# Two column-tiled products of eight, third and sixth, moved to fourth and fifth

## The diff under test

In both loops the products that are written as four column tiles are k = 3 and k = 4, not k = 2 and k = 5. The start flag stays on k = 0 and the stop flag and the semaphore on k = 7.

```diff
@@ latent
                 for k in range(8):
                     if k % 4 == 0:
                         e.wait_ge(ld_xt[c % 2][k // 4], 16 * (c // 2 + 1))
-                    if k in (2, 5):
+                    if k in (3, 4):
                         mm_cols(lambda p: bank(0, 0, 512, p, 32), lambda p: tl(o_wkv + 128 * k + p, 32),
                                 xt(c, k, 0, 512))
```

## The program it belongs to

```python
# x: (4, 4096, 1024), all float32; H=16 heads of HD=64, ROPE=32, LAT=128
xn = layernorm(x)
q  = rms_norm(heads(xn @ Wq))            # 64 wide, only the first 32 enter the scores
kv = xn @ Wkv                            # the latent, 128 wide
k  = rms_norm(heads(kv @ Wk));  v = heads(kv @ Wv)      # 32 wide
probs = softmax(causal(q[..., :32] @ k.T / sqrt(64)))
attn  = pad(probs @ v) @ Wo
ffn   = mx_quantize(xn) @ mx_quantize(weight).T + bias   # blocks of 32, a 6-bit grid
out = x + attn + ffn
```

## The kernel as it stood

| | |
|---|---|
| median of 3 runs | 1467.24 us (1463.82 to 1467.91) |
| the profiled execution | 1468.03 us, span of its slowest core 1466.5 us |
| spans of the cores, 0 to 7 | 1454.8, 1454.1, 1466.5, 1466.1, 1441.9, 1438.4, 1460.8, 1463.6 us |
| mean granted TensorE clock, 0 to 7 | 0.966, 0.963, 0.946, 0.944, 0.979, 0.985, 0.947, 0.944 |
| busy on the slowest core | TensorE 95%, VectorE 75%, ScalarE 47%, GpSimd 14% |
| chain that ended last | TensorE 81%, VectorE 10%, issue 3% |

### One profiled run, no edit

How to read it: one execution, slowest core, us unless ns; L and a number is a source line. 1 busy time by engine, 2 the same in 40 slices (tenths; PEclk the granted TensorE clock), 3 DMA queues, 4 the chain that set the end, 5 groups by cost and what they waited for, 6 DMA issues and landing times.

```text
span 1466.5 us, 22238 instructions; the slowest of 8 cores (1438.4 to 1466.5 us)
## 1 busy us (share of the span) xinstructions
PE 1398.0 (95%) x7696; PEld 504.5 (34%) x7696; DVE 1097.9 (75%) x1080; ACT 683.7 (47%) x861; POOL 210.9 (14%) x196
## 2 busy tenths in 40 slices
PE   4999999999999988999999999999999999999998
PEld 1333334334333333233333333333333323233233
DVE  1868777787687848887888787878787977878762
ACT  1133223333232355555555555555565556666640
POOL 0011011111111133021220302020300202003010
PEclk8978889988888999999999999999999999999999
DMA  9226435454362562232323323322322232313101
GB/s 294 95 75 176 113 110 173 104 156 147 84 176 74 132 206 58 66 94 65 94 54 83 76 56 96 71 66 72 94 58 67 57 83 63 79 37 94 37 8 57
DMA packets 38461, 139.42 MB, mean 95 GB/s; under 512 B 4944, under 2 KB 5072, under 8 KB 36176
## 3 DMA queue, kind: packets, MB, share of 16 engines
q1 hardware_dynamic: 30672, 112.83, 29.0%
q0 software_dynamic: 7680, 25.17, 5.6%
HBM read 104.43 MB, written 33.55 MB: 94 GB/s over the span
## 4 chain that ended last, share of the span: by engine, by line
PE 81%; DVE 10%; issue 3%; ACT 2%; DMA 1%; SPq 1%; POOL 1%; DVEq 0%; ACTq 0%; POOLq 0%
PE psB L423 59%; PE psA L423 20%; DVE arena L757 2%; PE psB L473 2%; ACT arena L858 2%; DMA arena<-x 1%; DVE arena L609 1%; PE psA L473 1%; POOL arena L415 1%; DVE arena L645 1%; DVE arena L638 1%; DVE arena L649 1%; DVE arena L647 1%; DVE arena L712 1%; SPq L294 1%
## 5 line engine op out<-in xcount | busy, mean ns | idle before, releaser
L423 PE MATMUL psB<-arena 128*32 128x512 f32 (+12 forms) x5236 | 1115.3, 572 | 22.1 <-DVE arena L757 6.4
L757 DVE TENSOR_TENSOR arena<-arena 128x2048 f32<-128x2048 f32 (+7 forms) x304 | 625.5, 2058 | 162.1 <-ACT arena L858 89.2
L423 PEld LDWEIGHTS psB<-arena 128*32 128x32 f32 (+2 forms) x5236 | 365.6, 141 | 680.2 <-issue 670.1
L423 PE MATMUL psA<-arena 32*128 32x512 f32 (+10 forms) x2076 | 454.0, 586 | 21.1 <-DMA arena<-wkv 6.8
L858 ACT ACTIVATE arena<-psA 128x1024 f32<-128x1024 f32 (+1 forms) x363 | 353.8, 1001 | 231.1 <-PE psA L423 114.0
L423 PEld LDWEIGHTS psA<-arena 32*128 32x128 f32 (+2 forms) x2076 | 154.6, 185 | 230.7 <-issue 225.4
L858 ACT ACTIVATE arena<-psB 128x1024 f32<-128x1024 f32 (+1 forms) x181 | 179.7, 993 | 111.6 <-PE psA L423 109.4
L415 POOL TENSOR_TENSOR arena<-arena 128x512 f32<-128x512 f32 (+1 forms) x80 | 103.5, 1296 | 745.3 <-ACT arena L858 745.2
L666 DVE TENSOR_REDUCE arena<-arena 128x16 f32<-128x512 f32 x32 | 21.9, 684 | 94.8 <-ACT arena L809 94.8
L384 POOL DMA_DIRECT2D v_d<-arena x64 | 40.2, 633 | 313.5 <-ACT arena L828 306.9
L816 ACT ACTIVATE arena<-arena 128x25 f32<-128x25 f32 x34 | 7.6, 224 | 137.9 <-DVE arena L680 115.9
(11 more groups left out here) (48 smaller groups left out, 474.9 us busy)
## 6 DMA issues: line engine op xcount, KB each, us to landing
arena<-x SPq DMA_DIRECT2D x48, 512.0 KB, 6.3
arena<-khat_d SPq DMA_DIRECT2D x40, 512.0 KB, 4.9
arena<-v_d SPq DMA_DIRECT2D x40, 512.0 KB, 7.4
arena<-xt SPq DMA_DIRECT2D x16, 1024.0 KB, 9.7
v_d<-arena POOLq DMA_DIRECT2D x64, 128.0 KB, 3.1
khat_d<-arena POOLq DMA_DIRECT2D x16, 512.0 KB, 4.1
xd_d<-arena POOLq DMA_DIRECT2D x16, 512.0 KB, 4.4
arena<-xd_d SPq DMA_DIRECT2D x16, 512.0 KB, 4.2
```

The costliest lines, as they stand in the source:

```text
L423: return e.matmul(out, lhsT, rhs, start=start, stop=stop, tile_position=tp, skip_group_check=skipg)
L757: e.tensor_tensor(acc, acc, pr, OP.add).then_inc(v_acc, 1)
```

## Expected

The prediction took TensorE to bound the projection stage, where the change acts; 40 switches saved at 0.35 us give 14 us, less 3 us for waits, so 1467 - 11 = 1456 us, range 1442 to 1473 us.

## Timing with the edit

The kernel now needs 0.64% less time.

| | before | after |
|---|---|---|
| median time | 1467.97 us (20 runs) | 1458.03 us (20 runs) |
| ratio, with its 95% interval | 1 | 0.9936 (0.9911 to 0.9960) |
| profiled execution: time, slowest span | 1468.03, 1466.5 us | 1462.5, 1461.0 us |

The change makes the kernel faster by 0.64%, that is 9.4 us (5.9 to 13 us) of 1467. The medians are of all runs; the ratio, here and in the experiments, leaves out single executions in which the cores of a die ran far slower.

The account below looks back on a forecast made before the run.

Parts of the forecast that it names:

- the 3 us taken off: Projection stage: deduction from the 14 us saving, for the first latent chunk waiting for loads and longer TensorE waits for VectorE.
- The place that is bound: Projection stage: TensorE bounds it, without idle time at clock 0.81 and busy 16.17 of 20 us at full clock.
- The main cause and its price: Projection products: a lone column-tiled product costs about 0.35 us extra, in the switch, not the tiles; two neighbours pay once.
- The sum: Projection stage: 32 q halves and 8 latent chunks, 40 x 0.35 = 14 us saved, less 3 us: 1467 - 11 = 1456 us.
- The way to a slower end: Projection stage: fewer gaps could hold TensorE at 0.81, costing about 25 us against 14 saved, near 1478 us; slower 0.22.

## Looking back

### Why the prediction was right

It forecast 1456 us, 11 us less than before; the median was 1458.03 us. One term of its sum, the 3 us taken off, was not found where it was put.

**The place that is bound.** It said that TensorE bounds the projection stage on the slowest core. That held: taking TensorE time out of this stage alone took 9.4 us (0.9936, 0.9911 to 0.9960) off the whole, and the attention behind it stayed at 945 us on cores without a stretch at the low clock in it.

**The main cause and its price.** It said that a column-tiled product costs about 0.35 us only because TensorE switches to column tiles and back, and that two neighbours pay once. That is the main cause, and the runs show it. A q half is the sum of eight products for 512 columns of q. With everything else equal, at granted clock 0.81, it takes 8.40 us with no switch, 8.76 with one (8.77 with four tiled neighbours), 9.12 with two, as before the change (9.13 with one full product between the tiled ones) and 9.49 with three. Each step is 0.36 or 0.37 us, and neither the number of tiled products nor their place moves it. The whole kernel follows the same count: 0.9903, 0.9936, 1 and 1.0052 of the time before with 0, 1, 2 and 3 switches, and 1.0017 (0.9994 to 1.0041) with two switches in other places. With one switch around four tiled neighbours it was 0.9978 (0.9950 to 1.0007): five executions took 1455.8 to 1461.9 us as with two neighbours, and four took 1467 us, in each of which one pair of cores ran at a clock of about 0.93. The Trainium skill, "TensorEngine Tiling (Array Packing)", section "Tiling Modes", says that changing the tiling mode, not just the tile, drains TensorE. The trace agrees: weight loads otherwise run during the matmul ahead of them, and only at the two borders does the next load start 0.93 and 1.03 us after the end of the last instead of 0.30 us.

**The sum.** 40 x 0.35 = 14 us was taken as TensorE's saving, and 3 us off for the first latent chunk and for longer waits for VectorE. By the measured price the saving is 40 x 0.36 = 14.4 us if every switch is made at 0.81 and 40 x 0.33 = 13.2 us at full clock; 11.7 us of it were found at the end of the stage, on cores of like clock. The rest did not go where the prediction put it: on these cores the waits for VectorE stayed (14.9 us before, 15.1 after). It had read full clock from one stretch of 20 us in which TensorE was busy for 16.17; over all the time between the low stretches on that core (229 to 306 and 466 to 520 us) TensorE was busy for 120.6 of 131 us. A part went to the clock, by an estimate from one execution of each kernel: 315 of 507 us ran at 0.81 where 315 of 519 in proportion would have made 308, so 7 x 0.19 = 1.3 us. The low stretches kept their length of 159 to 163 us, and the shorter stage had less time at full clock. The next 2 us, down to 9.4, lie within the interval. What the first latent chunk takes off was not measured.

**The way to a slower end.** It was a longer stay at the low clock, ending near 1478 us; its price of 25 us was not worked out, and the 0.53 against 0.43 us in it is the pace of half a product, not of a full one. The longer stay did show. Before, four cores (0, 1, 4, 5) spent only 0 to 21 us of the stage at 0.81, ended it at 492.5 to 499.1 us and waited 36 us for VectorE; in the profiled execution after, no core did so, the best two spending about 182 us there. In this execution it cost little, as the slowest core was at low clock before already and the others had slack to lose. In one of 19 executions after the change a pair of cores ran at 0.928 and the time was 1469.2 us, 11 us over the median. A core at 0.96 or more stood in six of 19 executions of the kernel before and in three of 19 after, so that the change altered the clock is not shown.

**What ends last now.** The slowest core of the profiled execution after left the stage early, at 502.3 us. But a stretch at 0.81 had begun on it at 484 us and lasted to 646 us, so 144 us of it fell into the attention:

```profile
core 6: us, PE busy (x) PEld busy (x) DVE busy (x) ACT busy (x) POOL busy (x), PEclk, DMA share, GB/s
...
520.00:560.00 40.00, 37.78 (x336) 15.29 (x328) 30.12 (x25) 21.11 (x27) 12.59 (x12) 0.81 0.17 54
560.00:600.00 40.00, 38.38 (x244) 13.37 (x241) 34.58 (x30) 22.38 (x26) 5.28 (x5) 0.81 0.28 80
600.00:640.00 40.00, 39.37 (x247) 13.60 (x249) 24.18 (x14) 18.89 (x22) 8.63 (x6) 0.81 0.20 60
680.00:720.00 40.00, 40.00 (x282) 14.05 (x281) 31.75 (x19) 22.08 (x25) 9.27 (x6) 1.00 0.31 80
```

The clock column shows 0.81 for three stretches of 40 us, and 1.00 again later. This core's attention took 958.7 us where cores without such a stretch take 945. Before, cores 0 and 1 met the same and took 956 us. So a core that gains in the projection can lose 11 to 14 us behind it, and which core ends last hangs on where its low stretches fall.

### What to carry to other kernels

Count the changes between full and column-tiled matmuls rather than the tiled matmuls: at the border the next weights are not loaded under the running matmul, and each pair of borders cost 0.36 us here. Read it from the distances between weight loads in one stretch of constant clock, then multiply by the number of places. Where the slowest core sets the time, compare cores of like clock, since a core that is not the slowest can lose 10 us without the time showing it.

### What the runs showed of the hardware

- The price of a switch to 128x32 tiles and back hardly follows the clock. At 1.00 the load starts on core 6 of the kernel after run 396.47 and 399.81 over seven half products of 0.43 us, which leaves 3.34 - 3.01 = 0.33 us; at 0.81 it is 0.36 us.
- The granted clock fell to 0.81 for stretches of nearly one length: 159 to 163 us in all six traces, unless the program ended first, for both cores of a pair (0 and 1, 2 and 3, and so on) at the same time. The two pairs of a die need not fall together: before, cores 2 and 3 ran at 0.81 from 69 to 228 us while cores 0 and 1 had full clock but for 3 to 7 us at 0.50 now and then.
- With three switches the clock stood higher: in each of three executions four to six cores had a mean of 0.964 or more. With fewer no order is seen: a core at 0.96 or more stood in none of nine executions with one switch around four neighbours, in two of nine without switches, three of 19 with one around two neighbours, two of seven with one full product between the tiled ones, and six of 19 of the kernel before.
- The attention of core 6 after the change keeps TensorE busy for 38.6 to 40 of each 40 us from 680 to 1120 us at clock 1.00, while the projection of core 2 before fell to 0.81 at 306 us after 45.2 busy us of 46. So the busy share alone does not set the level; what does was not tried.
